# Queries and keys of the second attention projected by batch, in two row tiles and two banks

### What is the reference?

```python
x = x + attn(layernorm(x))                     # 32 batches of 64 x 256
x = x + xattn(layernorm(x), ctx)
x = x + experts(layernorm(x))

def xattn(mask, encodings):                    # n=32, e=64, t=256
    qkv = transpose(mask, (0, 2, 1)) @ w_in.T + b_in
    q, k, v = split(qkv, 3)                    # 8 heads, d=8
    scores = einsum('bqhd,bkhd->bhqk', q, k) / sqrt(8)
    scores = where(abs(i - j) <= 64, scores, -max)
    o = einsum('bhqk,bkhd->bqhd', softmax(scores), v).reshape(n, t, e)
    y = relu(transpose(o @ w_out.T + b_out)) * encodings
    return einsum('nit,io->not', y, w_ct) + b_ct
```

### Which lines change?

The projection of a step moves from behind unit 9 to behind unit 11, ahead of the output product. It has one product for each batch (64 rows of input, queries and keys as its 128 outputs) instead of one for queries and one for keys (128 rows, weights padded with zeros). The two products lie in two row tiles and write to two banks. ScalarE reads them behind unit 0 of the next step instead of behind unit 11. In the device memory the two batches' rows of a term lie side by side, so a write has 1,024-byte pieces from 64 partitions where it had 512-byte pieces from 128, and a stack load gathers 512-byte pieces where it read 2,048 bytes in one. The product with `w_ct` gets a wait for the rests, as its bank is now shared. The early projections keep full rows and one bank, with the new layout.

```diff
--- before.py
+++ after.py
@@ -524,7 +524,7 @@
     rstd = sb("b_rstd", [P, SLOTS, 1])
     z = sb("b_z", [P, Z_SLOTS, D])
     out_bias = sb("b_out_bias", [P, 1])
-    split = sb("split", [P, SLOTS, 2, 3, D], BF16)
+    split = sb("split", [P, SLOTS, 3, 2, D], BF16)
     minus_one = sb("minus_one", [PARTS, 64], BF16)
     rest = sb("rest", [P, SLOTS, 2, D])
     stack = [sb(f"stack{i}", [P, SLOTS, 8, D], BF16) for i in range(2)]
@@ -534,7 +534,7 @@
     top_rest = sb("top_rest", [P, SLOTS, KB, 2, 4])
     top_parts = sb("top_parts", [P, SLOTS, KB, 64], BF16)
 
-    scratch = nc.dram_tensor("qk_terms", [SLOTS, 2, TERMS, D2, 2, 8, D], BF16, kind="Internal").ap()
+    scratch = nc.dram_tensor("qk_terms", [SLOTS, 2, TERMS, D2, 2, 4, 2, D], BF16, kind="Internal").ap()
     topT = sb("topT", [P, SLOTS, D], BF16)
     minus_mean = sb("b_minus_mean", [P, SLOTS, 1])
     tops = nc.dram_tensor("top_rows", [SLOTS, 2, 64, D], BF16, kind="Internal").ap()
@@ -620,6 +620,11 @@
             return c["band_in_16"][:].rearrange("p (u s c) -> p u s c", u=2, s=2)
         return c["band_end_16"][:].rearrange("p (u c) -> p u c", u=2)
 
+    two_banks = [ps_a[:, 0:D], ps_b[:, D:2 * D]]
+
+    def halves(ps):
+        return [ps[:, n * D:(n + 1) * D] for n in range(2)]
+
     LAGS = 8
     EARLIER = 3
     LATE = 5
@@ -633,8 +638,8 @@
 
             at = [m for m in range(TERMS) if ORDER[qk][m] == j]
             step = at[1] - at[0] if len(at) > 1 else 1
-            dst = scratch[s, qk, at[0]:at[-1] + 1:step].rearrange("m d g x t -> (d g x) m t")
-            part = split[:, s, qk, j, :].rearrange("p (o t) -> p o t", o=1).broadcast_to([P, len(at), D])
+            dst = scratch[s, qk, at[0]:at[-1] + 1:step].rearrange("m d g y n t -> (d g y) m (n t)")
+            part = split[64 * qk:64 * qk + 64, s, j, :, :].rearrange("p (o n) t -> p o (n t)", o=1).broadcast_to([64, len(at), 2 * D])
             sp.dma_start(dst, part).then_inc(written[s], 16)
 
         def first_parts(i, s):
@@ -665,7 +670,7 @@
             for qk in range(2):
                 for g in range(2):
                     sp.dma_start(stack[qk][64 * g:64 * g + ROWS, s, 4 * n:4 * n + 4, :],
-                                 scratch[s, qk, :, :, g, 4 * n:4 * n + 4, :].rearrange("m d x t -> (m d) x t")).then_inc(stacked[n][s], 16)
+                                 scratch[s, qk, :, :, g, :, n, :].rearrange("m d y t -> (m d) y t")).then_inc(stacked[n][s], 16)
 
         def write_tops(i, s):
 
@@ -732,7 +737,7 @@
 
             pool.wait_ge(part1_done, i + 1)
             want(pool, written[s], WRITES * 16 * (i // SLOTS))
-            pool.tensor_tensor(split[:, s, :, 2, :], rest[:, s, :, :], split[:, s, :, 1, :], ALU.subtract).then_inc(part2_done, 1)
+            pool.tensor_tensor(split[:, s, 2, :, :], rest[:, s, :, :], split[:, s, 1, :, :], ALU.subtract).then_inc(part2_done, 1)
 
         def deviations(i, s):
 
@@ -838,12 +843,12 @@
                                   start=(kb == 1), stop=(kb == 2), skip_group_check=True)
             m.then_inc(o_done, 1)
 
-        def project(i, ps):
+        def project(i, by_batch, rows):
 
             pe.wait_ge(norm_done, i + 1)
             want(pe, rest_done, 2 * i)
-            for qk in range(2):
-                m = pe.matmul(ps[:, qk * D:(qk + 1) * D], c["w_qk"][:, qk, :], z[:, i % Z_SLOTS, :], start=True, stop=True)
+            for n in range(2):
+                m = pe.matmul(by_batch[n], c["w_qk"][rows[n], n, :], z[rows[n], i % Z_SLOTS, :], start=True, stop=True)
             m.then_inc(qk_done, 1)
 
         def values(i):
@@ -886,7 +891,7 @@
 
             for i, first in enumerate(NORMED):
                 if t == first + 1 and what == "project":
-                    project(i, ps_b)
+                    project(i, halves(ps_b), [slice(0, P)] * 2)
                 if t == first + 2 and what == "bank free":
                     pe.wait_ge(rest_done, 2 * (i + 1))
             for i, first in enumerate(VALUED):
@@ -925,6 +930,7 @@
                 m.then_inc(zT3_done, 1)
             if u == 3 and live(t, 7):
 
+                want(pe, rest_done, 2 * min(t, TILES))
                 pe.wait_ge(gated_done, t - 7 + 1)
                 pe.matmul(ps_b[:, 0:D], c["w_ct"][:], gated[:], start=True, stop=True).then_inc(f_done, 1)
             if u == 3 and live(t, 4):
@@ -952,10 +958,6 @@
                 for half in range(2):
                     m = pe.transpose(ps_c[:, half * P:(half + 1) * P], on[:, half, :], c["ident"][:])
                 m.then_inc(onT_done, 1)
-            if u == 9 and live(t, 0):
-                want(pe, topT_copied, t - 3)
-                want(pe, zT3_copied, t - 7)
-                project(t, ps_a)
             if u == 11 and live(t, 8):
 
                 i = t - 8
@@ -965,6 +967,12 @@
                 for ch in range(2):
                     m = pe.matmul(ps_o[:, D:D + E], zT[:, ch, i, :], c["gate"][:, ch, :], start=(ch == 0), stop=(ch == 1))
                 m.then_inc(logits_done, 1)
+            if u == 11 and live(t, 0):
+                want(pe, topT_copied, t - 3)
+                want(pe, zT3_copied, t - 7)
+                want(pe, x2_done, t - 6)
+                want(pe, v_copied, t - 2)
+                project(t, two_banks, [slice(0, 64), slice(64, P)])
             if u == 11 and live(t, 6):
 
                 i = t - 6
@@ -1017,18 +1025,18 @@
             want(act, oq_done, i)
             nc.scalar.copy(oT[:, n, :], ps_o[:, 0:D]).then_inc(oT_copied, 1)
 
-        def first_part(i, s, ps):
+        def first_part(i, s, by_batch):
 
             act.wait_ge(qk_done, i + 1)
             want(act, written[s], WRITES * 16 * (i // SLOTS))
-            for qk in range(2):
-                nc.scalar.activation(split[:, s, qk, 0, :], ps[:, qk * D:(qk + 1) * D], ACT.Identity,
-                                     bias=c["b_qk"][:, qk:qk + 1]).then_inc(part0_done, 1)
+            for n in range(2):
+                nc.scalar.activation(split[:, s, 0, n, :], by_batch[n], ACT.Identity,
+                                     bias=c["b_qk"][:, n:n + 1]).then_inc(part0_done, 1)
 
         def second_part(i, s):
 
             act.wait_ge(rest_done, 2 * (i + 1))
-            nc.scalar.copy(split[:, s, :, 1, :], rest[:, s, :, :]).then_inc(part1_done, 1)
+            nc.scalar.copy(split[:, s, 1, :, :], rest[:, s, :, :]).then_inc(part1_done, 1)
 
         def copy_tops(i, s, ps):
 
@@ -1061,7 +1069,7 @@
                     want(act, v_done, i + 1 - Z_SLOTS)
                     nc.scalar.activation(z[:, i % Z_SLOTS, :], xres[:, i, :], ACT.Identity, bias=minus_mean[:, s, :], scale=rstd[:, s, :]).then_inc(norm_done, 1)
                 if t == first + 1 and what == "first":
-                    first_part(i, s, ps_b)
+                    first_part(i, s, halves(ps_b))
                 if t == first + 1 and what == "second":
                     second_part(i, s)
             if t in VALUED and what == "first":
@@ -1086,6 +1094,8 @@
                     act.wait_ge(y_done, i + 1)
                     want(act, gated_done, i)
                     nc.scalar.activation(yr[:], ps_b[:, 0:D], ACT.Relu, bias=out_bias[:]).then_inc(yr_done, 1)
+                if u == 0 and live(t, 1) and t - 1 >= AHEAD_STEPS:
+                    first_part(t - 1, (s0 - 1) % SLOTS, two_banks)
                 if u == 2 and live(t, 6):
                     copy_o(t - 6, 1)
                 if u == 3 and live(t, 4):
@@ -1105,8 +1115,6 @@
                     act.wait_ge(onT_done, i + 1)
                     want(act, y_done, i)
                     nc.scalar.copy(onT[:], ps_c[:, 0:D]).then_inc(onT_copied, 1)
-                if u == 11 and live(t, 0):
-                    first_part(t, s0, ps_a)
                 if u == 11 and live(t, 8):
                     act.wait_ge(logits_done, t - 8 + 1)
                     nc.scalar.copy(logits[:, t - 8, :], ps_o[:, D:D + E]).then_inc(logits_copied, 1)
@@ -1115,13 +1123,13 @@
         return body, early
 
     def vector_steps(dve):
-        def rests(i, s, ps):
+        def rests(i, s, by_batch):
 
             dve.wait_ge(part0_done, 2 * (i + 1))
             want(dve, part2_done, i - 2)
-            for qk in range(2):
-                nc.vector.scalar_tensor_tensor(out=rest[:, s, qk, :], in0=ps[:, qk * D:(qk + 1) * D], scalar=c["b_qk"][:, qk:qk + 1],
-                                               in1=split[:, s, qk, 0, :], op0=ALU.add, op1=ALU.subtract).then_inc(rest_done, 1)
+            for n in range(2):
+                nc.vector.scalar_tensor_tensor(out=rest[:, s, n, :], in0=by_batch[n], scalar=c["b_qk"][:, n:n + 1],
+                                               in1=split[:, s, 0, n, :], op0=ALU.add, op1=ALU.subtract).then_inc(rest_done, 1)
 
         def maxima(i, s, u):
 
@@ -1155,7 +1163,7 @@
                     nc.vector.tensor_copy(stats_ready[:], stats[0:1, s, 0:1]).then_inc(stats_seen, 1)
                     nc.vector.bn_aggr(mv[:, s, :], stats[:, s, :]).then_inc(mv_done, 1)
```

(20 more changed lines are left out.)

### What did one profiled run look like?

One profiled execution on the slowest core, in us unless ns is written; L12 is line 12 of the kernel. 1 busy time (PEld: TensorE's weight loads), 2 busy tenths in 40 slices (PEclk: granted clock), 3 DMA queues, 4 the chain that ended last, 5 costly groups with the idle time before them and its releaser, 6 DMA issues.

```text
span 436.9 us, 15190 instructions
## 1 busy us (share of the span) xinstructions
PE 403.5 (92%) x6188; PEld 269.9 (62%) x6188; DVE 293.7 (67%) x616; ACT 248.6 (57%) x575; POOL 197.2 (45%) x323
## 2 busy tenths in 40 slices
PE   7689999999999877988999999999999999999997
PEld 4346666667666655666676777767666444554575
DVE  2668888889978765766777777876675214249572
ACT  3246666766555434776787677887676544434400
POOL 7666577667556402335455456653433102133200
PEclk9889999999999998999999999999999999999999
DMA  5800026521300001445454555545420100000022
GB/s 180 287 14 26 15 86 176 175 62 49 99 14 2 11 1 44 127 135 146 135 167 126 162 165 154 157 137 154 138 95 24 35 0 1 1 0 0 2 96 97
DMA packets 45915, 38.20 MB, mean 87 GB/s; under 512 B 5270, under 2 KB 38934, under 8 KB 45846
## 3 DMA queue, kind: packets, MB, share of 16 engines
q1 hardware_dynamic: 45846, 37.23, 27.5%
HBM read 21.41 MB, written 15.73 MB: 85 GB/s over the span
## 4 chain that ended last, share of the span: by engine, by line
PE 40%; SPq 7%; ACT 5%; DMA 4%; DVE 3%; issue 2%; POOL 1%; DVEq 0%; POOLq 0%; ACTq 0%
PE b_ps_o L836 7%; PE b_ps_s L1379 4%; SPq L667 4%; PE b_ps_s L1387 4%; DMA stack<-top_rows 3%; PE b_ps_s L815 3%; PE b_ps_t L815 3%; PE b_ps_t L823 2%; PE b_ps_s L1539 2%; PE b_ps_s L823 2%; ACT b_prob L1082 2%; PE b_ps_b L929 2%; SPq L638 1%; PE b_ps_c L1539 1%; ACT split L1031 1%
## 5 line engine op out<-in xcount | busy, mean ns | idle before, releaser
L1136 DVE TENSOR_REDUCE b_top<-b_ps_s 128x2 f32<-128x384 f32 (+1 forms) x192 | 108.8, 591 | 46.3 <-PE b_ps_s L823 44.8
L1082 ACT ACTIVATE b_prob<-b_ps_t 128x384 f32<-128x384 f32 (+1 forms) x192 | 99.0, 532 | 59.0 <-PE b_ps_t L823 58.5
L823 PE MATMUL b_ps_t<-stack 51*64 51x128 bf16 (+1 forms) x1024 | 64.2, 231 | 0.0
L823 PE MATMUL b_ps_s<-stack 48*64 48x128 bf16 (+1 forms) x1024 | 63.2, 232 | 0.0
L823 PEld LDWEIGHTS b_ps_t<-stack 51*64 51x64 bf16 x1024 | 50.3, 108 | 0.0
L823 PEld LDWEIGHTS b_ps_s<-stack 48*64 48x64 bf16 x1024 | 46.5, 108 | 0.1
L836 PE MATMUL b_ps_o<-b_prob,b_v_bd 128*32 128x192 f32 (+1 forms) x1024 | 41.4, 302 | 0.0
L815 PE MATMUL b_ps_s<-band_in,identb 64*64 64x256 bf16 x256 | 35.1, 287 | 6.0 <-DVE prob L408 3.0
L815 PE MATMUL b_ps_t<-band_in,identb 64*64 64x256 bf16 x256 | 36.4, 289 | 4.5 <-DMA stack<-top_rows 3.8
L803 POOL TENSOR_TENSOR g_vare<-g_mv,consts 128x1 f32<-128x1 f32 x16 | 3.4, 214 | 75.2 <-DVE g_mv L1205 75.2
L190 POOL TENSOR_TENSOR kTm<-qkT,consts 128x512 f32<-128x512 f32 x32 | 32.6, 1042 | 4.6 <-ACT qkT L362 4.6
(11 more groups left out here) (194 smaller groups left out, 936.8 us busy)
## 6 DMA issues: line engine op xcount, KB each, us to landing
stack<-qk_terms SPq DMA_DIRECT2D x128, 96.0 KB, 2.3
qk_terms<-split SPq DMA_DIRECT2D x32, 192.0 KB, 2.5
qk_terms<-split SPq DMA_DIRECT2D x32, 128.0 KB, 2.2
consts<-in_consts SPq DMA_DIRECT2D x4, 630.5 KB, 5.5
xres<-in_x SPq DMA_DIRECT2D x16, 128.0 KB, 2.2
qk_terms<-split SPq DMA_DIRECT2D x32, 64.0 KB, 1.8
enc<-in_ctx SPq DMA_DIRECT2D x16, 128.0 KB, 2.1
out<-b_prob SPq DMA_DIRECT2D x8, 256.0 KB, 2.1
```

Of the source, the lines that this page charges most:

```text
L823: m = pe.matmul(ps[64 * x:64 * x + 64, col:col + w], left[r, s, at, 64 * kb:64 * kb + 64], right[r, s, at, tok:tok + w], start=False, stop ...
L1082: nc.scalar.activation(prob[:, n, START[b]:START[b] + COLS[b]], ps_t[u % 2][:, 0:COLS[b]], ACT.Exp, scale=float(D2) ** -0.5).then_inc(exp_ ...
L1136: nc.vector.tensor_reduce(dst, src, AX.X, ALU.max).then_inc(max_done, 1)
```

### What were the times without the change?

| | |
|---|---|
| time, median of three | 441.71 us |
| the profiled execution | 438.7 us, span 436.9 us |
| mean granted clock of TensorE | 0.988 of full speed |
| TensorE matmul busy | 403.5 us (92%) |
| VectorE busy | 293.7 us (67%) |
| ScalarE busy | 248.6 us (57%) |
| GpSimd busy | 197.2 us (45%) |
| query and key projection in the stage of steps (line 846) | 44 passes, 11.4 us busy |
| first parts (line 1025 for b_ps_a) | 22, median 488 ns |
| rests (line 1123 for b_ps_a) | 22, median 474 ns |
| stack loads | 128, 96.0 KB each, median 2.3 us from issue to landing |
| term writes | 32 each of 192, 128 and 64 KB, median 2.5, 2.2 and 1.8 us to landing |

### What happened to the run time?

Change in run time: +2.2%.

| | before | after |
|---|---|---|
| time, median | 442.03 us (four runs, 440.59 to 444.38) | 451.58 us (four runs, 449.12 to 455.50) |
| ratio to before | | 1.0219, 95% interval 1.0125 to 1.0313 |
| the profiled execution | 438.7 us, span 436.9 us | 455.5 us, span 453.7 us |
| mean granted clock of TensorE | 0.988 | 0.974 |
| 10 steps, first to last projection | 122.6 us | 131.2 us |

The kernel became 2.2% slower. The profiled execution after is the slowest of its four, so its span is not compared as a whole; the stage of steps is. Eleven steps have a projection, and from the first to the last there are ten step lengths.

What follows compares the result with a forecast made beforehand. TensorE was taken to set the pace in the overlapped stage, 58.59 of 60 us busy, with the changed product on the chain that ended last. Sum: 441.7 - 4.8 + 3.9 + 1.5 = 442.3 us, range 436.5 to 449.

Steps and rivals of the forecast that it cites:

- new place of the projection: Projection product on the chain that ended last: the forecast's sum held no term for what its new place costs.
- late reading: ScalarE's 0.85 us reading, put before the second exponential, makes TensorE's transposes about 0.35 us late: 3.9 us over 11 steps.
- row tiles: Query and key product, 0.87 us of the chain: tiles run two at a time, saving about 0.43 us a step, 4.8 us.
- transfers: Writes with half the pieces, stack loads with four: 0.1 to 0.2 us a step for added pieces, 1 to 2 us.
- slow case: Stack loads in four times the pieces hold the queue 0.7 us longer a step: 449 us.

### Why was the prediction wrong?

The main cause of the slowdown is the two moves: the projection from behind unit 9 to behind unit 11 of a step, and ScalarE's reading of it from there to behind unit 0 of the next step. With both of them alone, the layout, transfers, full rows and bank as before, the kernel took 448.6 us, 8.2 us more than the runs of the kernel before beside it, a ratio of 1.0219 (1.0151 to 1.0287). The whole change took 451.6 us against 442.0 us, a ratio of 1.0219 (1.0125 to 1.0313). Ten steps of the stage in which the second attention runs took 122.6 us before, 130.6 us with both moves, and 131.2 us with the whole change. The granted clock was 1.00 from 180 to 300 us in the traces of the kernel before, of both moves and of the whole change, so it is not behind this difference.

The forecast was 442.3 us, 0.6 us above the time before, with a range up to 449. Its terms, in us, beside what the ten steps of the traces show:

| term | forecast, eleven steps | measured, ten steps |
|---|---|---|
| new place of the projection | nothing | +3.7 |
| late reading | +3.9 | +4.2 |
| row tiles | -4.8 | -0.8 |
| transfers | +1.5 | +1.4 |

Two steps failed, and by about as much: the place of the projection was left out, and the row tiles were put far too high.

**The place of the projection: left out.** The forecast took the product's 0.87 us on the chain as time from which a cut comes off in full, and did not ask what its new place costs. Moved alone, from behind unit 9 to behind unit 11, it made the kernel 1.0% slower (444.99 us; 1.0014 to 1.0188) and ten steps 3.7 us longer. Behind unit 9 the product ran beside VectorE's work on the maxima, and TensorE has to wait for the maximum of unit 9 before unit 11. The timeline before:

```profile
249.45 1.03 PE L846 MATMUL b_ps_a<-b_z,consts 128*128 128x256 f32 x4
...
250.00 0.56 DVE L1136 TENSOR_REDUCE b_top<-b_ps_s 128x2 f32<-128x384 f32 x1
...
250.77 0.28 PE L815 MATMUL b_ps_s<-band_end,identb 64*64 64x256 bf16 x2
```

And in the changed kernel, with the place left empty:

```profile
260.69 0.56 DVE L1144 TENSOR_REDUCE b_top<-b_ps_s 128x2 f32<-128x384 f32 x1
...
261.31 0.30 PE L820 MATMUL b_ps_s<-band_end,identb 64*64 64x256 bf16 x2 [0.40 <-DVE b_top L1144]
```

After, unit 11 starts 0.06 us behind the end of the maximum (261.25) and TensorE stood idle for 0.40 us. Before, it started 0.21 us behind that end (250.56). So before the change the path through VectorE was only 0.15 us shorter than the one through the product. Taking out 0.87 us there shortened that piece of the step by 0.13 us (2.02 to 1.89). The end of the step grew by 0.73 us (1.08 to 1.81): 0.63 us for the product and 0.10 us for an output product that takes longer behind it (0.63 instead of 0.53). The chain named TensorE for the product, but a second path of nearly the same length ran beside it.

**The late reading: the size nearly right, the last step of the path not.** The forecast had ScalarE's 0.85 us of reading, put between the first and second exponentials, delay the rests on VectorE, and the transposes of TensorE behind unit 3 wait for the rests: about 0.35 us a step, 3.9 us over eleven steps. The reading moved alone gave 446.07 us, 1.0% slower, and ten steps 4.2 us longer, 0.42 us a step. In the changed kernel the piece from the first mask to those transposes went from 2.66 to 3.13 us. But on the longest chain TensorE waits for the pushed back exponential: it ends at 266.15, the scores by key of unit 3 start at 266.19, and the transposes follow at 266.77. The rests had ended at 266.67. With the reading moved alone the chain takes the same way.

**The row tiles: far too much.** The forecast had half of 0.87 us go, 4.8 us over eleven steps. Put back to full rows and one bank, the kernel took 454.2 us instead of 451.6, in runs that overlap, and ten steps 132.0 us instead of 131.2: the tiles are worth 0.8 us. The timeline of the changed kernel shows why:

```profile
262.31 0.48 PE L851 MATMUL b_ps_a<-b_z,consts 64*128 64x256 f32 x1
...
262.32 0.48 PE L851 MATMUL b_ps_b<-b_z,consts 64*128 64x256 f32 x1
...
262.63 0.38 PE L851 MATMUL b_ps_a<-b_z,consts 64*128 64x256 f32 x1
262.64 0.38 PE L851 MATMUL b_ps_b<-b_z,consts 64*128 64x256 f32 x1
...
262.94 0.30 PEld L982 LDWEIGHTS b_ps_b<-onT,consts 128*128 128x128 f32 x2 [0.33 <-issue]
262.94 0.70 PE L982 MATMUL b_ps_b<-onT,consts 128*128 128x256 f32 x2
```

The tiles do run in pairs, 0.01 us apart. But the pair and the next stand 0.32 us apart, and 0.63 us pass from the start of the product to that of the output product, where four full passes in the same place took 0.96 us. The output product then took 0.63 us of the chain instead of 0.43, and the load of its weights began only with it; behind full rows, in the kernel with both moves alone, the load began 0.22 us ahead:

```profile
242.08 0.41 PEld L974 LDWEIGHTS b_ps_b<-onT,consts 128*128 128x128 f32 x2
242.30 0.59 PE L974 MATMUL b_ps_b<-onT,consts 128*128 128x256 f32 x2
```

So 0.33 us won and 0.20 us given back, 0.13 us in a step without a transfer on the chain. Such a step shows it: 13.11 us with both moves and full rows, in the old layout and in the new, and 12.97 us after. The mean of the ten steps gains less, 0.08 us. The Trainium skill, "TensorEngine Tiling (Array Packing)", section Key Properties, says that "Changing tiling mode (not just tile) drains the TensorE"; the 0.33 us in which the weight load waited for nothing but its issue agree with that. In the kernel before, the first weight load in 64 x 64 tiles behind the full-array projection waited 0.33 us in the same way.

**The transfers: near in size by luck, the wrong part.** The forecast put 1 to 2 us on loads in four times the pieces, and its slow case, 449 us, on such loads holding the queue 0.7 us longer a step. With those loads alone the kernel did not change (441.48 us, ratio 0.9998, 0.9958 to 1.0039; ten steps 122.5 us). Their issue took 23 ns more (446 against 423), which over eight loads makes 0.2 us a step, an estimate. The writes, from 64 partitions in pieces of 1,024 bytes, took 608 ns to issue instead of 432, by the same kind of estimate 1.1 us over the six of a step, and the layout alone cost 3.4 us in ten steps. Beside the two moves it adds less, 132.0 - 130.6 = 1.4 us; that TensorE is then waiting anyway is the likely reason and was not shown.

In ten steps the kernels add up one behind the other: both moves 8.0 us, the layout beside them 1.4, less 0.8 for the row tiles, 8.6 us.

**What stays open.** The profiled execution of the changed kernel lost another 5.1 us at the seam between the stages, from the last self attention tiles to the first step: 174.86 - 152.23 = 22.63 us there, 167.72 - 150.15 = 17.57 us before. The granted clock was at 0.50, the lower of the two levels (1.2 GHz), in parts of it. The same stretch of the two traces, busy time of each engine and clock, before:

```profile
150.00:180.00 30.00, 23.99 (x511) 17.87 (x514) 20.10 (x40) 13.81 (x29) 3.98 (x12) 0.94 0.11 33
```

And after:

```profile
150.00:180.00 30.00, 23.49 (x338) 17.10 (x340) 17.17 (x31) 9.71 (x20) 4.20 (x9) 0.72 0.02 7
...
164.00:168.00 4.00, 3.54 (x13) 2.88 (x13) 0.85 (x2) 1.35 (x3) 0.00 (x0) 0.50 0.00 0
```

TensorE had been busy for 2.81 of the 4 us from 148 to 152 when the clock fell, to 0.82 in the next 4 us. The work at the seam is not longer by the change: it took the same 17.57 us with the new layout alone (clock 1.00 in this stretch), with the new layout and the moved projection, and with both moves in the old layout (0.94 each), and 20.31 us in the changed kernel with full rows, at 0.75. So the seam goes with the clock. Nor does the clock make the slowdown: at a mean clock of 0.988 the changed kernel took 449.12 us, and the kernel before 437.34 to 442.38 us in eight runs. Whether the change makes the low clock at the seam more frequent was not settled.

### What carries over to other kernels?

Work on the longest chain is not free to move: look at what the other engines do beside it, and move it only when its old place does not fall to another wait and its new one has a hole. In the changed kernel ScalarE has a hole of 1.23 us at the end of a step, where it read the projection before, and the reading stands between two exponentials for which TensorE waits. Price a product in row tiles together with the load of the weights behind it, and a transfer by what its issue takes on the queue as well as by its pieces.

### What did the hardware show that was not expected?

- Two row tiles of 64 rows, 256 columns in fp32, started 0.01 us apart, but pair followed pair after 0.32 us and the full-array product behind them waited 0.33 us for its weights' issue: 0.13 us won in a step of the 0.43 us expected.
- A write of the same bytes with half the pieces, each twice as long, took 608 ns of SyncE's queue instead of 432 ns. What in its shape makes it longer was not tried.
- Loads of the same bytes in 512-byte pieces instead of 2,048-byte ones landed 0.3 us later (2.6 against 2.3 us), and the kernel was not measurably slower for it (ratio 0.9958 to 1.0039).
- Between 150 and 180 us the granted clock was 0.72 in the profiled execution of the changed kernel and 0.94 in that of the kernel before, and the same work at the seam took 22.63 us instead of 17.57 us.
